# The place of VectorE's second addition in a step of an attention loop: behind the reduction, or between product and weighting

## The chip, the cores and the metric

One NeuronCore of a Trainium2 chip runs the whole program in one launch. The metric is the device time of that launch in microseconds (us). TensorE (PE) does the matmuls, VectorE (DVE), ScalarE (ACT) and GpSimd (POOL) the rest; SP issues most DMAs. Each engine works off its own queue in order; between engines there are only semaphores.

## The reference

A graph attention layer over 3125 nodes and 50000 edges, sorted by their source, and behind it a feed-forward layer. Cut to the attention, which the change touches:

```python
q, k, v = split(layernorm(x) @ Wqkv + bqkv)            # 16 heads of 8, 8 and 16
ke = k[t] + (edge_attr @ Wk_rpe + bk_rpe)               # per edge: s source, t target
qe = q[s] * 8 ** -0.5 + (edge_attr @ Wq_rpe + bq_rpe)
compat = einsum('ehd,ehd->eh', qe, ke)
attn = segment_softmax(compat, s)                       # over the edges of a source
x = x + segment_sum(v[t] * attn, s)                     # a row of 256 per node
```

The feed-forward layer then keeps the best 1561 rows by a router, runs 256 to 1024 to 256 with GELU, and adds.

## The kernel before, in words

`order_edges` (not touched) sorts the edges into tiles of 128 whose sources all lie in one bucket of 128 nodes. `attend` runs over them, `feed_forward` follows. `attend` takes 440 tiles in 110 batches of 4; four batches are a chunk (16 tiles), 28 chunks in all. Each engine runs the same list of steps, one for each batch, b = 0 to 3 within a chunk (`all_steps`, L796): three chunks are written out, seven turns of a loop with three chunks each follow, then the rest and eight steps more in which the last batches drain. In one step the engines work on different batches:

- GpSimd gathers key and value rows of a batch (four indirect DMAs, L882) into a ring of 12 batches, `kv_ring`. It may fill a place once VectorE's weighting of the batch 12 earlier is done (L879). SP loads records and query blocks.
- TensorE (L1144) makes, in this order: the transposes of one-hot matrices (L1187), the first sums (`sums(range(0, 1))`, L1189), transposes of the edge attributes (L1204), keys and queries of the next batch from attributes into `ps_qk` (L1212) and the gathered keys (L1216), the second sums (L1219), and the query matmuls (L1230). A sum (L1157) multiplies the one-hot matrix of two tiles with their weighted values and leaves a block of 128 nodes by 272 in one of three PSUM banks `ps_z`, taken in turn. So sum number j needs the addition of number j-3 to be done: the first sums of a step need the second addition of VectorE's step before, the second sums the first addition of the same step (L1155). L1212 writes the bank that VectorE's product reads, and waits for the product of the same step (L1210).
- VectorE (L1071) in each step: the first addition `add_sums(0)` (L1083, `acc += ps_z`, at a bucket whose number is loaded into a register), the product of keys and queries (L1105), the weighting of the batch six steps back (`weigh`, L1090, 1024 columns), the reduction to scores (L1120), the second addition `add_sums(1)` (L1125). In step b=2 the weighting stands behind the second addition, as its weights are made only then.
- The softmax maximum of a chunk goes through VectorE in between: b=0 has two scans (L1020, L1024) and `part_values`, b=1 has `carries` ahead of the product, which waits for TensorE's L1180, and `full_maxima` (L1042) between weighting and reduction, with two scans (L1048, L1050) and the subtraction that releases ScalarE's exponential `weight_rows` (L965). b=2 has `factors`, b=3 `rescale_carried`.
- ScalarE (L902) makes `node_rows` (L923), one-hot matrices, `attr_rows`, the keys' copy and, once a chunk, `weight_rows` (L965) and the copy of the transposed weights (L936), which VectorE's weighting of b=2 waits for.

The order of the work is written out by hand: each engine executes its list as it stands, and each wait holds up all that is behind it on its engine. An addition waits for the one before it (`added`, L1081) and for its sums (L1082).

Of the kernel before, what the change touches and what calls it, by code (L numbers as in the profile page):

```python
# [656 lines left out]
def attend(nc, c, x_in, records, kv_rows):  # L657
# [7 lines left out]
    with ExitStack() as ctx:  # L665
# [57 lines left out]
        def side(which, tiles=slice(0, BATCH)):  # L723
            return P_qk[:].rearrange("p (t s d) -> p t s d", t=BATCH, s=2)[:, tiles, which]
# [55 lines left out]
        def batch(n, cyc, p, b, d):  # L780

            q = p + (b + d) // NBATCH
            return n * NBATCH + (b + d), n + (b + d) // NBATCH, cyc + q // RING, q % RING, (b + d) % NBATCH

        def bank(q, b, k):

            return P_z[(2 * (q * NBATCH + b) + k) % 3][0:BN, 0:ACCW]

        def exists(number, total=TOTAL):
            return not isinstance(number, int) or 0 <= number < total  # L790
# [26 lines left out]
        def buckets(engine, first_tile, count):  # L817
            _, regs = nc.values_load_multi_w_load_instructions(
                gt[0:1, bass.ds(first_tile, count)], engines=[engine], min_val=0, max_val=NB - 1,
                skip_runtime_bounds_check_because="counted from 0 and clamped to NB - 1 where it is made")  # L820
            return regs
# [148 lines left out]
        def _(dve):  # L970
# [47 lines left out]
            def scan_forward(m):  # L1018
                dve.wait_ge(rows_ready, m + 1)
                counted(nc.vector.tensor_tensor_scan(run[:, 0], changes[:, 0:W], P_max[:, 0:W], BIG, ALU.add, ALU.min))  # L1020

            def scan_backward(m):
                after(m, 1)
                counted(nc.vector.tensor_tensor_scan(run[:, 1, ::-1], changes[:, W:0:-1], run[:, 0, ::-1], BIG, ALU.add, ALU.min))  # L1024

            def part_values(m):
                after(m, 2)
                counted(nc.vector.tensor_tensor(end_values[:], part_of[:], run[:, 1, 0:W:W - 1].unsqueeze(2).broadcast_to([128, 2, PARTS]), ALU.mult))

            def carries(m):  # L1030
                dve.wait_ge(ends_gathered, m + 1)
                dve.wait_ge(pen_ready, m + 1)
                after(m, 3)
                counted(nc.vector.tensor_tensor_scan(chain_f[:, 1:PARTS + 1], pen[:, 0], P_max[0:HEADS, W + PARTS:W + 2 * PARTS], chain_f[:, 0:1], ALU.add, ALU.min))
                counted(nc.vector.tensor_tensor_scan(chain_b[:, ::-1], pen[:, 1, ::-1], P_max[0:HEADS, W:W + PARTS][:, ::-1], BIG, ALU.add, ALU.min))
                after(m, 5)
                counted(nc.vector.tensor_tensor(carry_heads[:, 0], chain_f[:, 0:PARTS], pen[:, 2], ALU.add))
                counted(nc.vector.tensor_tensor(carry_heads[:, 1, 0:PARTS - 1], chain_b[:, 1:PARTS], pen[:, 2, 1:PARTS], ALU.add))
                after(m, 6)
                counted(nc.vector.tensor_copy(chain_f[:, 0:1], chain_f[:, PARTS:PARTS + 1]))  # L1040

            def full_maxima(m):  # L1042
                dve.wait_ge(carry_spread, m + 1)
                counted(nc.vector.tensor_tensor(carry_parts[:], part_of[:], P_max[:, W + 2 * PARTS:W + 4 * PARTS].rearrange("p (j k) -> p j k", k=PARTS), ALU.mult))
                after(m, 9)
                counted(nc.vector.tensor_reduce(carry[:], carry_parts[:], AX.X, ALU.add))
                after(m, 10)
                counted(nc.vector.tensor_tensor_scan(run[:, 2], changes[:, 0:W], P_max[:, 0:W], carry[:, 0:1], ALU.add, ALU.min))  # L1048
                after(m, 11)
                counted(nc.vector.tensor_tensor_scan(run[:, 3, ::-1], changes[:, W:0:-1], run[:, 2, ::-1], carry[:, 1:2], ALU.add, ALU.min))  # L1050
                after(m, 12)
                dve.wait_ge(exp_ready, m + 1)
                nc.vector.tensor_tensor(shifted[:, 0:W], P_max[:, 0:W], run[:, 3], ALU.subtract)

                nc.vector.tensor_tensor(shifted[0:HEADS, W:W + 1], carry[0:HEADS, 0:1], run[0:HEADS, 3, 0:1], ALU.subtract).then_inc(shifted_ready, 1)

            def factors(m):
                dve.wait_ge(exp_ready, m + 2)
                counted(nc.vector.scalar_tensor_tensor(factor[:], ident[0:HEADS, 0:HEADS], weight_rows[0:HEADS, W:W + 1], ident[0:HEADS, 0:HEADS], ALU.mult, ALU.subtract))
# [11 lines left out]
            def step(n, cyc, p, b):  # L1071
                m = n - 1
                B, g, rg, pg, bb = batch(n, cyc, p, b, 0)
                Z, gz, rz, pz, bz = batch(n, cyc, p, b, -ADD_LAG)
                V, gv, rv, pv, bv = batch(n, cyc, p, b, -WEIGH_LAG)
                maxima = exists(m, NSC)

                def add_sums(k):
                    if exists(Z):
                        a = acc[:, bass.ds(regs[2 * k], 1), :].rearrange("p a d -> p (a d)")  # L1080
                        dve.wait_ge(added, Z * BATCH + (2 * k + 2 * BATCH))  # L1081
                        dve.wait_ge(sums_ready, Z * BATCH + (RING * SC + 2 * k + 2))  # L1082
                        nc.vector.tensor_tensor(a, a, bank(pz, bz, k), ALU.add).then_inc(added, 2)  # L1083

                def weigh():
                    if exists(V):
                        tiles = slice(bv * BATCH, (bv + 1) * BATCH)
                        dve.wait_ge(weights_ready, gv + 1)
                        dve.wait_ge(sums_ready, V * BATCH + (RING * SC - BATCH))
                        nc.vector.tensor_tensor(weighted[:, bv % 2, :, :, 0:HEAD_V],  # L1090
                                                kv[:, pv, tiles, QK:KV].rearrange("p t (h d) -> p t h d", d=HEAD_V),
                                                P_weights[:, bv * BATCH * HEADS:(bv + 1) * BATCH * HEADS].rearrange("p (t h) -> p t h", h=HEADS).unsqueeze(3).broadcast_to([128, BATCH, HEADS, HEAD_V]),
                                                ALU.mult).then_inc(weighted_ready, 1)

                if exists(Z):
                    regs = buckets(DVE_ENGINE, Z * BATCH, BATCH)
                    dve.wait_ge(acc_rescaled, gz + 1)
                add_sums(0)
                if b == 1 and maxima:
                    carries(m)  # L1100
                if exists(B):
                    dve.wait_ge(keys_ready, B + 2)
                    dve.wait_ge(q_ready, B + 3)
                    dve.wait_ge(score_ready, B + (NBATCH + 1))
                    nc.vector.tensor_tensor(product[:].rearrange("p (t d) -> p t d", d=QK), keys[:, bb % 2].rearrange("p (t d) -> p t d", d=QK),  # L1105
                                            side(0), ALU.mult).then_inc(product_ready, 1)
                if b != 2:
                    weigh()
                if b == 0 and maxima:
                    scan_forward(m)  # L1110
                if b == 1 and maxima:
                    full_maxima(m)
                if b == 2 and maxima:
                    factors(m)
                if exists(B):
                    dve.wait_ge(product_ready, B + 2)

                    dve.wait_ge(rows_transposed, n + 1)
                    k0 = bb * BATCH // PT
                    nc.vector.tensor_reduce(score[:, pg, :, k0:k0 + BATCH // PT, :].rearrange("p i k h -> p k i h"),  # L1120
                                            product[:].rearrange("p (k i h d) -> p k i h d", i=PT, h=HEADS, d=HEAD_QK), AX.X, ALU.add).then_inc(score_ready, 1)
                if b == 0 and maxima:
                    scan_backward(m)
                    part_values(m)
                add_sums(1)  # L1125
                if b == 2:
                    weigh()
                if isinstance(n, int) and n == 0 and b == 2:
                    chain_structure()
                if b == 3 and maxima:  # L1130
                    rescale_carried(m, (p - 1) % RING)

            all_steps(dve, step)

        @block.tensor
# [442 lines left out]
```

## Time and profile before

| | us |
|---|---|
| median of 3 runs | 1417.13 (1416.05 to 1422.75) |
| the profiled execution's own time | 1421.73 |
| its span, first to last instruction | 1420.0 |
| busy: PE matmul / DVE / ACT / POOL | 1198.3 / 1069.5 / 659.3 / 808.8 |
| steady part of the attention loop | about 640 to 1165 us of the span |
| last gather / last addition of the attention | 1155.8 / 1209.5 |

The profile of one execution is read by its spans: how long each engine was busy, how long it stood idle ahead of an instruction, and whose end released it. PE is a matmul, PEld a weight load, which runs beside matmuls. Matmuls of one line that follow each other are merged into one row (x4), and their duration covers the group.

### The profile page before, as it was taken

How to read it: one execution, taken by the hardware profiler on the slowest of the kernel's cores; microseconds unless marked ns; L12 is line 12 of the kernel's file. 1: busy time of each engine (PE TensorE's matmuls, PEld its weight loads, DVE VectorE, ACT ScalarE, POOL GpSimd, SP SyncE). 2: the span in 40 equal slices, each digit the busy share in tenths (PEclk: the TensorE clock that was granted, in tenths of full speed). 3: DMA queues.
4: the chain of work that ended last, by engine and by line, in shares of the span. 5: the costliest groups of instructions: out<-in, count | busy, mean ns of one | idle time of the engine just before them, and what ended most of it. 6: DMA issues, size and time to landing. Idle time of an engine off the chain costs nothing. (4 is left out here: it accounts for less than half of the span.)

```text
span 1420.0 us, 31047 instructions
## 1 busy us (share of the span) xinstructions
PE 1198.3 (84%) x8087; PEld 957.3 (67%) x8087; DVE 1069.5 (75%) x3295; ACT 659.3 (46%) x1692; POOL 808.8 (57%) x851
## 2 busy tenths in 40 slices
PE   5687887787788787279999999999999998699996
PEld 5576665666566665157777777777777776477775
DVE  9676676667667666337888888888888888875998
ACT  0222232223222222258777777777777772333331
POOL 0077777777777777577777777777777740000000
PEclk9856655656565555569999999999999998799998
DMA  9310110111011011578777777777777792301002
GB/s 215 103 36 29 35 35 28 35 35 34 29 35 34 29 34 36 136 212 222 210 215 219 203 214 215 196 224 215 205 209 218 200 145 78 80 1 47 1 0 91
DMA packets 149185, 161.19 MB, mean 114 GB/s; under 512 B 77494, under 2 KB 126214, under 8 KB 148886
## 3 DMA queue, kind: packets, MB, share of 16 engines
q0 software_dynamic: 40704, 98.60, 25.7%
q1 hardware_dynamic: 104542, 57.69, 14.9%
q10 hardware_dynamic: 3896, 4.37, 1.1%
q8 instruction: 21, 0.34, 0.1%
q14 instruction: 22, 0.18, 0.0%
HBM read 117.02 MB, written 23.43 MB: 99 GB/s over the span
## 5 line engine op out<-in xcount | busy, mean ns | idle before, releaser
L882 POOL DMA_INDIRECT kv_ring<-kv_rows,rec x440 | 421.3, 957 | 156.7 <-issue 133.0
L446 POOL DMA_INDIRECT edge_records<-record,slot x392 | 384.0, 980 | 140.0 <-issue 134.6
L1157 PE MATMUL ps_z<-weighted,onehot 128*128 128x272 f32 x880 | 248.4, 406 | 28.4 <-DVE acc L1083 28.3
L1157 PEld LDWEIGHTS ps_z<-weighted,onehot 128*128 128x128 f32 x880 | 160.3, 193 | 57.7 <-DVE acc L1083 22.3
L638 PEld LDWEIGHTS ps_a<-running,low_rows 128*128 128x128 f32 x784 | 142.3, 276 | 33.3 <-issue 33.3
L638 PE MATMUL ps_a<-running,low_rows 128*128 128x25 f32 x784 | 140.6, 337 | 9.8 <-issue 9.7
L930 ACT ACTIVATE distance<-iota_row,rec 128x128 f32<-128x128 f32 x440 | 139.2, 390 | 0.4 <-DMA rec<-edge_records 0.4
L1090 DVE TENSOR_TENSOR weighted<-kv_ring,ps_weights 128x1024 f32<-128x1024 f32 x110 | 133.3, 1212 | 5.0 <-ACT weights L936 5.0
L1216 PE MATMUL ps_qk<-kv_ring,ident 128*128 128x256 f32 x440 | 117.9, 391 | 3.4 <-DMA kv_ring<-kv_rows,rec 3.4
L628 PE MATMUL ps_a<-ident_bf,low_b 128*128 128x128 bf16 x392 | 94.1, 290 | 30.5 <-DVE same_before L551 30.5
L1083 DVE TENSOR_TENSOR acc<-acc,ps_z 128x272 f32 x220 | 94.4, 429 | 33.1 <-PE ps_z L1157 21.3
L1105 DVE TENSOR_TENSOR product<-keys,ps_qk 128x512 f32<-128x512 f32 x110 | 75.4, 686 | 53.5 <-PE ps_qk L1230 43.7
L551 DVE SCALAR_TENSOR_TENSOR same_before<-ps_a,src_f,below 128x128 f32<-128x128 f32 x392 | 113.1, 344 | 0.1
L1230 PEld LDWEIGHTS ps_qk<-q_pair,node_rows 128*128 128x128 bf16 x1320 | 78.0, 99 | 39.2 <-issue 39.1
L470 ACT ACTIVATE record<-attr_sb 128x432 bf16 (+1 forms) x49 | 27.6, 563 | 160.5 <-SPq L421 158.5
L1230 PE MATMUL ps_qk<-q_pair,node_rows 128*128 128x128 bf16 x1320 | 94.3, 222 | 5.5 <-ACT keys L946 5.5
L615 PE MATMUL ps_a<-ident_bf,low_hot_b 128*128 128x128 bf16 x392 | 48.3, 299 | 54.9 <-DVE high_hot_b L527 54.9
L629 PE MATMUL ps_a<-ident_bf,whole_b 128*128 128x128 bf16 x392 | 94.4, 286 | 0.0
L946 ACT ACTIVATE keys<-ps_qk 128x512 f32<-128x512 f32 x110 | 65.7, 597 | 61.8 <-PE ps_qk L1216 61.5
L1533 PE MATMUL ps_y<-kv_ring,hidden 128*128 128x256 f32 x400 | 90.7, 385 | 2.2 <-ACT hidden L1369 2.0
L509 DVE SCALAR_TENSOR_TENSOR q_whole<-ps_a,bq_scaled 128x128 f32<-128x128 f32 x25 | 7.3, 292 | 113.0 <-PE ps_a L649 113.0
L1523 PE MATMUL ps_h<-ff_normed_t,kv_ring 128*128 128x320 f32 (+1 forms) x320 | 90.0, 443 | 0.9 <-issue 0.9
(221 smaller groups left out, 2331.1 us busy)
## 6 DMA issues: line engine op xcount, KB each, us to landing
q_pair<-q_sb SPq DMA_DIRECT2D x220, 96.0 KB
rec<-edge_records SPq DMA_DIRECT2D x28, 480.0 KB, 6.0
kv_ring<-kv_rows,rec POOLq DMA_INDIRECT x440
edge_records<-record,slot POOLq DMA_INDIRECT x392, 2.2
kv_rows<-kv_out SPq DMA_DIRECT2D x25, 192.0 KB
x_sb<-in_x_dram ACTq DMA_DIRECT2D x1, 3072.0 KB
attr_sb<-in_edge_attr_dram SPq DMA_DIRECT2D x1, 2646.0 KB
out_dram<-kv_ring SPq DMA_DIRECT2D x4, 640.0 KB
```

What stands on the lines that cost most here:

```text
L446: nc.gpsimd.indirect_dma_start(out=records, out_offset=bass.IndirectOffsetOnAxis(ap=slot[:, u, k:k + 1], axis=0), in_=record[:, u, k, :], ...
L551: last = nc.vector.scalar_tensor_tensor(same_before[:, k], S0[k // 4][0:EP, (k % 4) * EP:(k % 4 + 1) * EP], src_f[:, bass.ds(n * HALF + k, ...
L628: nc.tensor.matmul(to, low_b[:, bass.ds(n * HALF + k, 1)].broadcast_to([EP, 128]), ident_b[:], start=True, stop=False)
L629: last = nc.tensor.matmul(to, whole_b[:, bass.ds(n * HALF + k, 1)].broadcast_to([EP, 128]), ident_b[:], start=False, stop=True)
L638: last = nc.tensor.matmul(L0[0:EP, k * NB:(k + 1) * NB], low_rows[:, u, k], before, start=True, stop=True)
L882: nc.gpsimd.indirect_dma_start(out=kv[:, u, t, :], out_offset=None, in_=kv_rows, in_offset=bass.IndirectOffsetOnAxis(ap=rec[:, u, t, DST:D ...
L930: last = nc.scalar.activation(distance[:, t], iota[:, 0:BN], ACT.Abs, scale=-1.0, bias=rec[:, pa, ba * BATCH + t, LOW:LOW + 1])
L1083: nc.vector.tensor_tensor(a, a, bank(pz, bz, k), ALU.add).then_inc(added, 2)
L1090: nc.vector.tensor_tensor(weighted[:, bv % 2, :, :, 0:HEAD_V], kv[:, pv, tiles, QK:KV].rearrange("p t (h d) -> p t h d", d=HEAD_V), P_weig ...
L1157: last = nc.tensor.matmul(bank(pz, bz, k), onehot[:, pz, bz * BATCH + 2 * k + t], weighted[:, bz % 2, 2 * k + t].rearrange("p h d -> p (h ...
L1216: last = nc.tensor.matmul(side(1, slice(2 * i, 2 * i + 2)), ident[:], kv[:, pg, bb * BATCH + 2 * i:bb * BATCH + 2 * i + 2, 0:QK], start=Fa ...
L1230: last = nc.tensor.matmul(side(0)[:, k], node_rows[:, bb % 2, k * 128:(k + 1) * 128], q[:, j], start=False, stop=j == 2, skip_group_check= ...
```

## The change

In VectorE's step the second addition moves from behind the reduction (and behind the first chunk's scans, in step b=0) to the place right behind the product, ahead of the weighting. That holds for every step, in the steps written out and in the loop; waits, operands and the number of instructions stay as they are. In step b=2 the order becomes product, second addition, `factors`, reduction, weighting. In the last steps, which have no product, the two additions follow each other.

```diff
                     nc.vector.tensor_tensor(product[:].rearrange("p (t d) -> p t d", d=QK), keys[:, bb % 2].rearrange("p (t d) -> p t d", d=QK),
                                             side(0), ALU.mult).then_inc(product_ready, 1)
+                add_sums(1)
                 if b != 2:
                     weigh()
                 if b == 0 and maxima:
...
                 if b == 0 and maxima:
                     scan_backward(m)
                     part_values(m)
-                add_sums(1)
                 if b == 2:
                     weigh()
```

## Rows read from the trace of the kernel before

**Rows 1.** Engines' busy time in one chunk of the loop; columns as named in the first line.
```profile
core 0: us, PE busy (x) PEld busy (x) DVE busy (x) ACT busy (x) POOL busy (x), PEclk, DMA share, GB/s
...
682.00:702.90 20.90, 19.99 (x161) 16.14 (x161) 17.62 (x37) 16.07 (x43) 15.72 (x18) 1.00 0.81 222
```

**Rows 2.** Waits, 600 to 1150 us; columns as named in the first line.
```profile
engine line waited for: us in total, times, longest us
...
POOL kv_ring L882 <- DVE weighted L1090: 23.7, 40, 1.2
...
PE ps_z L1157 <- DVE acc L1083: 21.1, 24, 0.9
...
DVE acc L1083 <- DVE acc L1083: 6.2, 26, 0.4
...
PE ps_qk L1216 <- DMA kv_ring<-kv_rows,rec: 0.8, 1, 0.8
```

**Rows 3.** Timeline around steps b=1 and b=2 of one chunk, 900 to 923 us.
```profile
start us, us, engine line op out<-in xcount [idle before <-releaser]
...
907.35 0.69 DVE L1105 TENSOR_TENSOR product<-keys,ps_qk 128x512 f32<-128x512 f32 x1
...
907.96 1.21 DVE L1090 TENSOR_TENSOR weighted<-kv_ring,ps_weights 128x1024 f32<-128x1024 f32 x1
...
911.26 0.39 PE L1187 MATMUL ps_rows<-ident_b,onehot 128*128 128x128 bf16 x4
...
911.47 0.67 DVE L1120 TENSOR_REDUCE score<-product 128x64 f32<-128x512 f32 x1
911.57 0.42 ACT L965 ACTIVATE weight_rows<-shifted 128x257 f32<-128x257 f32 x1 [0.31 <-DVE shifted L1055]
911.90 0.58 ACT L923 ACTIVATE node_rows<-ps_rows 128x512 bf16<-128x512 bf16 x1
912.06 0.41 DVE L1083 TENSOR_TENSOR acc<-acc,ps_z 128x272 f32 x1
...
912.53 1.18 PE L1157 MATMUL ps_z<-weighted,onehot 128*128 128x272 f32 x4 [0.89 <-DVE acc L1083]
912.71 0.44 DVE L1083 TENSOR_TENSOR acc<-acc,ps_z 128x272 f32 x1 [0.23 <-DVE acc L1083]
913.06 0.68 DVE L1105 TENSOR_TENSOR product<-keys,ps_qk 128x512 f32<-128x512 f32 x1
...
913.66 0.35 PEld L1204 LDWEIGHTS ps_rows<-ident_b,rec 128*114 128x114 bf16 x4
...
913.94 0.37 PEld L1212 LDWEIGHTS ps_qk<-wstack,attr_rows 114*128 114x128 bf16 x4
...
915.88 0.42 DVE L1083 TENSOR_TENSOR acc<-acc,ps_z 128x272 f32 x1
```

**Rows 4.** Line 818, 910.5 to 913.2 us: duration ns min/median/max, first and last start.
```profile
L818 DVEq TENSOR_LOAD <-bucket_of_tile x1: 343/343/343, 911.6 to 911.6; - x1
```

**Rows 5.** Timeline of the first chunk, 618 to 664 us.
```profile
622.61 0.67 DVE L1105 TENSOR_TENSOR product<-keys,ps_qk 128x512 f32<-128x512 f32 x1
...
623.40 0.56 PEld L1212 LDWEIGHTS ps_qk<-wstack,attr_rows 114*128 114x128 bf16 x4 [0.40 <-issue]
```

**Rows 6.** Timeline behind the loop, 1161 to 1186 and 1186 to 1242 us.
```profile
1163.57 1.16 PE L1157 MATMUL ps_z<-weighted,onehot 128*128 128x272 f32 x4 [0.81 <-DVE acc L1083]
...
1183.11 0.42 ACT L965 ACTIVATE weight_rows<-shifted 128x257 f32<-128x257 f32 x1 [5.31 <-DVE shifted L1055]
...
1184.16 2.15 PE L1157 MATMUL ps_z<-weighted,onehot 128*128 128x272 f32 x4 [3.39 <-DVE acc L1083]
...
1186.10 0.63 PE L1198 MATMUL ps_weights<-ident,weight_rows 128*128 128x128 f32 x2
...
1187.19 1.22 DVE L1090 TENSOR_TENSOR weighted<-kv_ring,ps_weights 128x1024 f32<-128x1024 f32 x1 [1.97 <-ACT weights L936]
...
1200.09 2.15 PE L1157 MATMUL ps_z<-weighted,onehot 128*128 128x272 f32 x4 [2.48 <-DVE acc L1083]
```

**Rows 7.** Engines' busy time right behind the first long idle, as rows 1.
```profile
1184.10:1186.00 1.90, 1.84 (x4) 1.40 (x5) 1.01 (x3) 0.00 (x0) 0.00 (x0) 0.50 0.00 0
```

**Rows 8.** Groups of instructions, 600 to 1150 us: busy us, mean ns, idle before.
```profile
L882 POOL DMA_INDIRECT kv_ring<-kv_rows,rec x425 | 406.9, 957 | 144.0 <-issue 120.3 <-DVE weighted L1090 23.7
```

## The prediction

> **What bounds the kernel now.** I began with the engine shares by stretch. In one chunk of the attention loop (four steps, 20.9 us) TensorE is busy 19.99 us, VectorE 17.62, ScalarE 16.07, at a granted clock of 1.00 [rows 1]. So TensorE sets the pace there, and of its time only about 0.9 us a chunk is idle. The list of waits says where that 0.9 us is: the first sums of a step (L1157) wait for an addition on VectorE, 24 times between 600 and 1150 us, 21.1 us in total, or 0.88 us each; no other wait of the matmuls comes near, and the gathered rows are waited for once, for 0.8 us [rows 2].
>
> The timeline of one chunk shows which step it is [rows 3]. The reader is to see three queues. VectorE in step b=1 starts its product at 907.35 and runs without a pause through weighting (907.96), the scans of `full_maxima` (their end releases ScalarE at 911.57) and the reduction (911.47); only then, at 912.06, comes the second addition, the one that the diff moves. TensorE has finished the transposes of step b=2 at 911.65 and then stands until 912.53, just behind the end of that addition at 912.47. In the steps b=0, b=2 and b=3 VectorE has fewer instructions, its second addition is done before TensorE asks for the bank, and no such wait is in the list.
>
> **What the addition waits for.** Its sums were made by TensorE in the step before, ahead of the matmuls with the queries on which the product waits. So right behind the product it finds everything ready: no wait is created where it is put. What is queued behind it on VectorE is weighting, scans and reduction, and those are late by one slot. No DMA, no SP instruction and no GpSimd instruction moves; only GpSimd's wait for the weighting is touched (last rival).
>
> **The cost, step b=1 to b=2.** Nothing is removed or added, 110 of these additions change places; where steps have slack (b=0, 2, 3) I cost this at nothing, covered by VectorE's idle time before its product (it waits there for the query matmuls) and, if that cover went, it would cost one slot of 0.35 us.
> - Slot of an addition in an unbroken row: 912.71 to 913.06, start to start, 0.35 us. So weighting, scans, the release of ScalarE and the reduction come 0.35 later [rows 3].
> - Behind the reduction the slot from 912.06 to 912.71 goes: 0.65 us. It is longer than 0.35 because the two additions stand next to each other and the second waits for the first, 0.23 us idle [rows 3]; that wait occurs 26 times, 6.2 us in total [rows 2]. In the new order a whole product or reduction lies between two additions. The register load for the bucket (0.34 us at 911.6 [rows 4]) comes about 0.2 later, and still ends beside the reduction, with nearly nothing to spare: I give it 0.04.
> - So the product of step b=2 starts 0.65 - 0.35 - 0.04 = 0.26 earlier, at 912.80, and ends at 913.48 (0.68 long).
> - TensorE no longer waits at L1157. Its sums could start 0.89 us earlier. What is late next? First ScalarE: `weight_rows` ends at 911.57 + 0.42 + 0.35 = 912.34, `node_rows` at 911.90 + 0.58 + 0.35 = 912.83; L1204 needs the latter, and L1212 loads its weights 0.28 behind L1204, near 913.15. Second VectorE: L1212 writes the bank that the product of b=2 reads, and must wait for 913.48. In the one case where the trace shows this wait, the product ended at 623.28 and the weights were loaded at 623.40, 0.12 later [rows 5]. So L1212 loads at 913.60 instead of 913.94 [rows 3]: 0.34 us gained. The wait of 0.89 becomes one of about 0.5 at L1212; most of the gap moves and does not go.
> - Bounds: at the least nothing of the 0.23 is saved, gain 0.34 - 0.23 = 0.11 (it doesn't go below nothing: even then 0.65 - 0.23 = 0.42 leaves the row in front of the product and only 0.35 comes in); at the most the release takes 0.06, as from 912.47 to 912.53, and the load costs nothing: 0.44. I take 0.34, nearest to rows of the same instructions.
> - From L1212 to the next chunk's L1180, the only thing by which VectorE's row of b=1 begins, all is TensorE's own work, so the gain is kept. With the wait at 1163.57 [rows 6] there are 25: 25 x 0.34 = 8.5 us (2.8 to 11).
>
> A rule that speaks against the 0.23: the Trainium skill, "VectorE: DVE Perf Modes", section "The DRAIN you can't avoid", says that after each op the pipe empties before the next starts, and that a semaphore behind every copy cost nothing extra in a row of eight. By that rule two neighbouring additions pay nothing for their wait and the change saves none of it; the sum would be rival 2's. The trace disagrees: the pair stands 0.23 us apart, where weighting starts before the product's recorded end (907.96 against 908.04).
>
> **The tail.** Past the last product (from 1178 us) the same order leaves TensorE idle for 3.39 us before 1184.16 and 2.48 before 1200.09, while its sums wait for the moved addition behind the scans; a group of four matmuls then takes 2.15 us instead of 1.16 [rows 6], at a granted clock of 0.50 [rows 7]. In the new order these sums run beside the scans. The transposes of the weights then wait for `weight_rows` alone: 1183.11 + 0.35 + 0.42 = 1183.88. From their start to that of the weighting it is 1.09 (1186.10 to 1187.19), so weighting starts near 1185.0 instead of 1187.19: some 2.1 us. The second time the idle is 2.48 and not 3.39, and I take the same share of it, 1.5 us. Against it, with no product between them the two additions of a tail step now stand side by side: 0.2 us in each of about five steps that lie on the path, and in the step between the two idles the weighting is one slot later for the scan behind it. I take 3.6 - 1.1 = 2.5 us, with ends of -1 (eight steps pay 0.2, the scans were the path anyhow) and 4.
>
> **Sum**: 8.5 + 2.5 = 11.0 us. The profiled execution took 1421.73 (span 1420.0, 1.73 around it), so it would take 1410.7. It lies 4.6 us (0.3%) above the median of the runs, 1417.13; the same 11.0 off the median gives 1406.1, and I forecast 1406.
>
> **Rivals.**
> 1. *The wait goes altogether.* If the product of b=2 were not late next, TensorE would get back 0.88 x 25 = 22 us, with the tail 24.5: 1392.6. For it: the sums' wait is the one large idle of TensorE. Against it: the product's end at 913.74 stands only 0.2 before L1212 at 913.94, so L1212 can't load at 913.15.
> 2. *The gap between neighbouring additions stays* (something else than the neighbour makes it: register operations or the drain). Then the chunk gains 0.11, 2.8 us in all, with a tail of 2: 1412.3, within 0.5%. For it: each pair of additions needs its bucket numbers loaded into registers [rows 4]. Against it: in b=3 the first addition, at 915.88, stands right behind a weighting and shows no idle [rows 3].
> 3. *GpSimd becomes the bound, slower.* Weighting frees the ring slots for GpSimd's gathers, and it is 0.35 later in three steps of four. Price: if the gathers set the pace, 0.35 a chunk, 25 x 0.35 = 8.8, less a tail of 1: 1425. For it: GpSimd's gathers and the gaps between them fill the whole stretch (406.9 + 144.0 of 550 us) [rows 8], 23.7 of it waiting for weighting [rows 2]. It decides once a chunk of TensorE falls under 16 gathers of 0.957 + (144.0 - 23.7) / 425 = 1.24, or 19.8 us. Against it: a chunk goes from 20.9 to 20.6 only, and the matmuls waited for gathered rows only once [rows 2].
>
> That the change doesn't reach TensorE at all is excluded by the wait's end, 0.06 behind this addition.
>
> **How the numbers follow.** About 0.5%, 7 us, is what a measurement of this kernel can tell from no change. Forecast (gain of 7 to 15): 0.62. Rival 1: 0.08. Rival 2, with all other ways to a small gain: 0.22. Rival 3: 0.08. Faster by over 0.5%: 0.62 + 0.08 = 0.70; within: 0.22; slower: 0.08. The forecast's own bounds are 11 + 4 = 15 and 2.8 - 1 = 2 us of gain, 1402 to 1415; the upper end takes in rival 2. Below I go part of the way to rival 1, to 1397, and leave out its rest and rival 3, hardly more than 0.15.
>
> **What would show it.** Right: in the new profile L1157 has no wait for an addition; L1212 waits for the product, some 0.5 us, about 25 times; a chunk is 20.5 to 20.6 us long; no idle stands before the first addition of b=2; the tail's idle of 3.39 is broken up. The forecast is wrong if L1212 waits under 0.2 (rival 1), if the 0.23 stands before another addition and L1212 waits 0.7 (rival 2), or if L1216 waits for gathered rows in each chunk (rival 3).

## The result and the profile after

The changed kernel takes 1404.61 us (median of 4 runs, 1402.65 to 1408.64) against 1417.38 for the kernel before on the same chip: ratio 0.9899, 95% interval 0.9874 to 0.9924. The forecast was 1406, faster. The profiled execution took 1408.64 us with a span of 1406.9, 13.1 us below the span before.

One chunk of the loop (columns as in rows 1) takes 20.44 us instead of 20.9 [rows 1]; over 24 chunks the mean is 20.51 instead of 20.95, from the table below.

```profile
682.46:702.90 20.44, 20.24 (x160) 16.04 (x161) 17.45 (x38) 15.91 (x43) 15.41 (x17) 1.00 0.81 224
```

The list of waits of the new kernel, 600 to 1150 us, answers to [rows 2]:

```profile
DVE acc L1083 <- PE ps_z L1157: 26.9, 45, 1.0
...
PEld ps_qk L1212 <- issue: 7.9, 25, 0.4
...
POOL kv_ring L882 <- DVE weighted L1090: 9.1, 30, 0.3
...
PE ps_qk L1212 <- DVE product L1105: 5.1, 25, 0.2
```

The line "PE ps_z L1157 <- DVE acc" with its 21.1 us is gone, and so is "DVE acc <- DVE acc" with 6.2. In their place L1212 waits for the product, 25 times 0.20 us. GpSimd waits less for the weighting (9.1 us, before 23.7), not more, and L1216 waits for gathered rows only once, 0.4 us at its weight load.

The timeline of the same steps b=1 and b=2 in the new kernel, 900 to 923 us, answers to [rows 3]:

```profile
901.95 0.11 PEld L1180 LDWEIGHTS ps_max<-end_values,head_of 128*16 128x16 f32 x2
...
902.99 0.69 DVE L1105 TENSOR_TENSOR product<-keys,ps_qk 128x512 f32<-128x512 f32 x1
...
903.60 0.43 DVE L1083 TENSOR_TENSOR acc<-acc,ps_z 128x272 f32 x1
...
903.94 1.21 DVE L1090 TENSOR_TENSOR weighted<-kv_ring,ps_weights 128x1024 f32<-128x1024 f32 x1
...
905.48 0.75 DVE L1048 TENSOR_TENSOR_SCAN run<-changes,carry,ps_max 128x256 f32<-128x256 f32 x1
...
906.26 0.75 DVE L1050 TENSOR_TENSOR_SCAN run<-changes,carry,run 128x256 f32<-128x256 f32 x1
...
906.90 0.39 PE L1187 MATMUL ps_rows<-ident_b,onehot 128*128 128x128 bf16 x4
...
907.12 1.14 PE L1157 MATMUL ps_z<-weighted,onehot 128*128 128x272 f32 x4
...
907.45 0.67 DVE L1121 TENSOR_REDUCE score<-product 128x64 f32<-128x512 f32 x1
...
908.04 0.41 DVE L1083 TENSOR_TENSOR acc<-acc,ps_z 128x272 f32 x1
908.18 0.20 PEld L1198 LDWEIGHTS ps_weights<-ident,weight_rows 128*128 128x128 f32 x2 [0.35 <-issue]
...
908.39 0.67 DVE L1105 TENSOR_TENSOR product<-keys,ps_qk 128x512 f32<-128x512 f32 x1
908.57 0.29 PEld L1204 LDWEIGHTS ps_rows<-ident_b,rec 128*114 128x114 bf16 x4 [0.19 <-issue]
...
909.17 0.34 PEld L1212 LDWEIGHTS ps_qk<-wstack,attr_rows 114*128 114x128 bf16 x4 [0.31 <-issue]
909.21 0.60 PE L1212 MATMUL ps_qk<-wstack,attr_rows 114*128 114x256 bf16 x4 [0.20 <-DVE product L1105]
...
915.60 0.47 DVE L1069 TENSOR_TENSOR acc<-acc,rescale 128x272 f32 x1 [0.23 <-DVE rescale L1064]
```

Read it from L1180, which starts VectorE's row in both kernels (906.31 before, 901.95 now). The moved addition stands at 903.60 in a slot of 0.34 us. The sums (907.12) start right behind the transposes at 906.90, while VectorE is still at `full_maxima`, and wait for nothing. Reduction, addition and product (907.45, 908.04, 908.39) follow each other with no idle; from reduction to product it is 0.94 us, before it was 1.59. The product of b=2 starts 6.44 behind L1180, before 6.75. L1212's weights load 7.22 behind it, before 7.63: that is 0.41 us, most of what a chunk gained. In nearly every chunk of the loop the two distances are 7.23 and 7.63. From L1212 to the next L1180 most chunks take 13.21 us instead of 13.24, and every third some 0.3 more in both kernels.

The last steps, behind the loop, answer to [rows 6]:

```profile
1173.16 0.42 ACT L965 ACTIVATE weight_rows<-shifted 128x257 f32<-128x257 f32 x1 [5.65 <-DVE shifted L1055]
...
1173.64 0.44 PE L1198 MATMUL ps_weights<-ident,weight_rows 128*128 128x128 f32 x2 [1.63 <-ACT weight_rows L965]
...
1174.22 1.16 PE L1157 MATMUL ps_z<-weighted,onehot 128*128 128x272 f32 x4
...
1174.71 1.20 DVE L1090 TENSOR_TENSOR weighted<-kv_ring,ps_weights 128x1024 f32<-128x1024 f32 x1
```

The idle of 3.39 us is down to 1.63 in front of L1198, the group of four sums takes 1.16 us and not 2.15, and weighting follows `weight_rows` after 1.55 us instead of 4.08. That the group takes 1.16 us is the clock and not the order. In a second trace of the same kernel ("changed, again" below) the idle is the same and the group takes 2.15 us as before:

```profile
1172.11 0.62 PE L1198 MATMUL ps_weights<-ident,weight_rows 128*128 128x128 f32 x2 [1.64 <-ACT weight_rows L965]
...
1172.69 2.15 PE L1157 MATMUL ps_z<-weighted,onehot 128*128 128x272 f32 x4
```

The granted clock was 0.52 from 1172.08 to 1175.48 us there, and 1.00 from 1173.60 to 1177.00 us in the first trace.

For the comparison of kernels I cut each trace at three marks: the weight load for the transposes of `weight_rows` in the third chunk, the same in the last chunk of steps with full work (24 chunks later), and the first transposes of the feed-forward part. The stretches "loop" and "end" between them don't contain the ordering of the edges ahead of them, whose end moved by up to 7 us from trace to trace. Each row is one trace; "both" is the first addition of b=2 behind the product together with the filler rows apart. "Ratio" is to the kernel before on the same chip.

| kernel | loop | end | ratio (95%) |
|---|---|---|---|
| before | 502.78 | 55.87 | |
| changed | 492.23 | 53.44 | 0.9899 (0.9874 to 0.9924) |
| only b=1 | 492.14 | 56.94 | 0.9898 (0.9856 to 0.9940) |
| all but b=1 | 502.61 | 55.81 | 0.9996 (0.9980 to 1.0012) |
| b=1 ahead of the reduction | 492.25 | 58.05 | 0.9925 (0.9904 to 0.9946) |
| first addition of b=2 behind the product | 487.26 | 55.84 | 0.9870 (0.9838 to 0.9903) |
| spare slot in b=2 | 500.27 | 53.47 | 0.9985 (0.9974 to 0.9996) |
| spare slot in b=3 | 492.23 | 53.79 | 0.9924 (0.9901 to 0.9948) |
| filler rows apart | 492.24 | 54.35 | 0.9922 (0.9900 to 0.9943) |
| both | 487.39 | 53.21 | 0.9883 (0.9866 to 0.9900) |
| changed, again | 492.25 | 54.62 | 0.9895 (0.9871 to 0.9920) |
| both, again | 487.21 | 53.10 | 0.9884 (0.9863 to 0.9906) |
| last steps only | 502.62 | 53.10 | 0.9988 (0.9971 to 1.0004) |

So between these two traces the change brings 10.55 us in the loop and 2.43 at the end, 12.98 of the 13.1 by which the span fell. The loop is firm: the second trace of the changed kernel differs by 0.02. The end is not: it differs by 1.18, so the gain there is 1.25 or 2.43. The clock in the 16 us behind the weights' transposes was 0.79 in the one and 1.00 in the other.

### The profile page after: what moved, and what is told of

The parts are those of the page before. It is cut to its first block and busy times, and to the rows that moved or that the text cites. A ratio compares the mean times of both kernels' runs of the same rounds, so it can differ in the third digit from the quotient of the medians.

```text
span 1406.9 us, 31047 instructions
## 1 busy us (share of the span) xinstructions
PE 1193.1 (85%) x8087; PEld 946.6 (67%) x8087; DVE 1065.1 (76%) x3295; ACT 655.8 (47%) x1692; POOL 808.7 (57%) x851
## 5 line engine op out<-in xcount | busy, mean ns | idle before, releaser
L1157 PE MATMUL ps_z<-weighted,onehot 128*128 128x272 f32 x880 | 243.8, 400 | 1.7 <-DVE weighted L1090 1.3
L1157 PEld LDWEIGHTS ps_z<-weighted,onehot 128*128 128x128 f32 x880 | 158.2, 190 | 26.6 <-DVE weighted L1090 2.7
L638 PEld LDWEIGHTS ps_a<-running,low_rows 128*128 128x128 f32 x784 | 138.9, 270 | 30.9 <-issue 30.9
L638 PE MATMUL ps_a<-running,low_rows 128*128 128x25 f32 x784 | 137.7, 333 | 9.8 <-issue 9.7
L1216 PE MATMUL ps_qk<-kv_ring,ident 128*128 128x256 f32 x440 | 118.8, 394 | 3.4 <-DMA kv_ring<-kv_rows,rec 3.4
```

Source lines behind the costliest of these rows:

```text
L638: last = nc.tensor.matmul(L0[0:EP, k * NB:(k + 1) * NB], low_rows[:, u, k], before, start=True, stop=True)
L1157: last = nc.tensor.matmul(bank(pz, bz, k), onehot[:, pz, bz * BATCH + 2 * k + t], weighted[:, bz % 2, 2 * k + t].rearrange("p h d -> p (h ...
L1216: last = nc.tensor.matmul(side(1, slice(2 * i, 2 * i + 2)), ident[:], kv[:, pg, bb * BATCH + 2 * i:bb * BATCH + 2 * i + 2, 0:QK], start=Fa ...
```

## The experiments

**Which step pays?** Two halves of the change. First only the steps b=1:

```diff
-                add_sums(1)
+                if b == 1:
+                    add_sums(1)
...
+                if b != 1:
+                    add_sums(1)
```

> The second addition moves only in the steps b=1; in b=0, 2 and 3 it stays behind the reduction. My theory (the gain comes from b=1 alone, where the product of b=2 moves forward by 0.31 us): the loop keeps its 20.44 us a chunk, L1212 still waits 0.20 us for the product, and the time is that of the changed kernel, 12 to 14 us below the kernel before; the last steps, where three of four now have no two additions side by side, may give up to 1 us more. Rival (every step gives its share of the gain): a quarter to a half of it, 3 to 7 us.

Loop 492.14: the whole gain, and the changed kernel's L1212 (L1215 in this file) waits 0.20 us, 24 times. The end was expected up to 1 us shorter and is 3.5 us longer than the changed kernel's; the experiments with the filler rows deal with that. Then all steps but b=1:

> The reverse: the second addition moves in b=0, 2 and 3 and stays behind the reduction in b=1. My theory: L1157 waits 0.89 us for the addition again, 24 times, a chunk takes 20.87 us, and the time is that of the kernel before within 2 us. Rival (every step gives its share): 6 to 10 us below the kernel before.

Loop 502.61, ratio 0.9996: nothing. The wait is back (waits, 650 to 1140 us; lines of the file are shifted, L1160 is the sums' L1157):

```profile
PE ps_z L1160 <- DVE acc L1083: 20.2, 23, 0.9
```

The rival by which each step gives its share is out: the loop's gain is that of b=1 alone.

**Does the early start of the sums pay, or the parted additions?** In b=1 the addition stands behind the scans, ahead of the reduction:

```diff
-                add_sums(1)
+                if b != 1:
+                    add_sums(1)
...
                 if b == 1 and maxima:
                     full_maxima(m)
+                if b == 1:
+                    add_sums(1)
```

> As the changed kernel, but in b=1 the second addition stands behind the scans, just ahead of the reduction, so that weighting, scans and the release of ScalarE are not late. The two additions are still parted by the reduction. My theory (the product of b=2 is what L1212 waits for, and only the 0.23 to 0.31 us between neighbouring additions made it earlier): the sums wait again for this addition, but only some 0.3 us, L1212 still stands behind the product, and a chunk takes 20.4 to 20.5 us: same time as the changed kernel in the loop, within 2 us; in the last steps, where the sums wait behind the scans, up to 2 us are lost. Rival (what paid was that the sums start 0.9 us earlier): half of the gain is lost, 6 us above the changed kernel.

Timeline of one chunk, 905 to 912 us:

```profile
908.81 1.18 PE L1160 MATMUL ps_z<-weighted,onehot 128*128 128x272 f32 x4 [0.29 <-DVE acc L1083]
...
909.62 0.67 DVE L1105 TENSOR_TENSOR product<-keys,ps_qk 128x512 f32<-128x512 f32 x1
...
910.40 0.34 PEld L1215 LDWEIGHTS ps_qk<-wstack,attr_rows 114*128 114x128 bf16 x4
```

The sums wait again, 0.29 us, and the loop is just as long, 492.25. L1215 (L1212 of the changed kernel) loads 0.11 behind the product's end at 910.29, as it did at 909.17 behind 909.06. What pays in the loop is the product's earlier place, not the sums'. At the end, where the sums and not the product are late, this order loses, as expected: TensorE idles 2.79 and 2.56 us again. It loses more than the 2 us expected, 4.6 and 3.4 against the two traces of the changed kernel, 1.0 of it in a wait for a query block.

**Does this row of VectorE hold TensorE one for one?** One unused addition of constants, a slot of about 0.35 us, ahead of the product of b=2, and in a second kernel between product and addition of b=3:

```diff
+                    if b == 2:
+                        nc.vector.tensor_tensor(spare[:], ident[:, None, :].broadcast_to([128, 2, 128]), ones[:, None, :].broadcast_to([128, 2, 128]), ALU.add)
                     dve.wait_ge(keys_ready, B + 2)
```

> The changed kernel with one more VectorE instruction (an addition of constants over 256 columns, its result unused), ahead of the product in b=2, behind the first addition: it takes about 0.35 us of VectorE's row. My theory (what L1212 of b=2 waits for is the product at the end of this row): L1212's wait grows from 0.20 to about 0.5 us, a chunk takes 20.44 + 0.3 to 0.35 = 20.75 to 20.8 us, and the time is 8 to 9 us above the changed kernel. Rival (the path is TensorE's or ScalarE's, the wait at L1212 only a rest): under 0.1 us a chunk, up to 2.5 us in all.

> The same extra instruction in b=3, between the product and the second addition, so that addition, weighting and reduction of b=3 come 0.35 us later. My theory (b=3 has slack, and the gathers are not the pace): a chunk stays at 20.44 us and the time at that of the changed kernel within 2 us. Rival (GpSimd's gathers, released by the weighting, are the pace): some 0.3 us a chunk, 8 us. Rival 2 (the end of b=3 sets the start of b=0 through rescale): the matmuls of L1168 wait and the chunk grows by part of the 0.35.

In b=2 the slot costs 500.27 - 492.23 = 8.04 us over 24 chunks, 0.335 each, and the wait at L1215 grows from 0.20 to 0.54 in the mean (waits, 645 to 1215 us):

```profile
PE ps_qk L1215 <- DVE product L1108: 13.4, 25, 0.5
```

In b=3 it costs nothing in the loop (492.23), though it delays the weighting that frees places for the gathers: neither the gathers nor `rescale` set the pace here.

**What is late next?** The first addition of b=2 moves behind the product as well:

```diff
-                add_sums(0)
+                if b != 2:
+                    add_sums(0)
...
+                if b == 2:
+                    add_sums(0)
+                    if maxima:
+                        factors(m)
                 add_sums(1)
```

> As the changed kernel, but in b=2 the first addition stands behind the product and not ahead of it, with the small factors instruction between the two additions. It takes one slot of 0.35 us out of the row that ends in the product of b=2. My theory (this row is what holds L1212): the product of b=2 starts 0.35 earlier, L1212's wait of 0.20 goes, the transposes behind ScalarE's node_rows are late next, and a chunk falls to 20.1 to 20.25 us, 5 to 8 us below the changed kernel. Rival A (TensorE's own row or ScalarE's node_rows already holds L1212 as much as the product does): at most 0.1 us a chunk, 0 to 2 us. Rival B (GpSimd's 16 gathers become the pace near 20.0 us a chunk): the wait for gathered rows at L1216 appears in each chunk, and the gain stops there.

The loop falls by another 4.97 us, 0.21 a chunk, just under the 5 to 8 expected and above rival A. The end is 2.4 us longer. On the same chip the median is 1406.05 us and that of "only b=1" 1409.81, but the intervals of their ratios overlap. Timeline of one chunk, 900 to 913 us:

```profile
906.55 0.67 DVE L1124 TENSOR_REDUCE score<-product 128x64 f32<-128x512 f32 x1
...
907.25 0.69 DVE L1106 TENSOR_TENSOR product<-keys,ps_qk 128x512 f32<-128x512 f32 x1
907.28 0.20 PEld L1201 LDWEIGHTS ps_weights<-ident,weight_rows 128*128 128x128 f32 x2 [0.35 <-issue]
...
907.67 0.29 PEld L1207 LDWEIGHTS ps_rows<-ident_b,rec 128*114 128x114 bf16 x4 [0.19 <-issue]
...
908.06 0.34 PEld L1215 LDWEIGHTS ps_qk<-wstack,attr_rows 114*128 114x128 bf16 x4
```

The product starts 6.20 behind the chunk's L1183 (901.05), 0.24 earlier than in the changed kernel and not 0.35. The rest is in the reduction: the addition started 0.59 behind the reduction's start (907.45 to 908.04 above), the product, which waits for its result, stands 0.70 behind (906.55 to 907.25). L1215 follows the product by 0.12, stands 0.39 behind L1207 and has no idle before it, and the list of waits has none for the product any more. TensorE idles in front of L1201 and L1207 (0.35 and 0.19), so I take ScalarE's `weight_rows` and `node_rows` to be the next bound; no run tested that. L1219 waits for no gathered rows, so rival B didn't come.

**Why was the end longer?** The kernels "only b=1" and "first addition of b=2 behind the product" waited 2.1 and 2.3 us for query blocks in the last chunks. Their DMA engines are full there, at a low rate. The last tiles hold filler records, and all fillers name the same row for the gather. One edit gives them different rows (the counts that other engines wait for grow by one with it):

```diff
+                nc.gpsimd.iota(empty[:, :, DST].bitcast(I32), pattern=[[1, SPARE]], base=0, channel_multiplier=SPARE).then_inc(made, 1)
```

> The changed kernel; only the records that fill up buckets and the last tiles name rows 0 to 1791 of the key and value rows instead of row 0 alone. It asks why the transfers fill the DMA engines (share near 1.0 at 140 to 150 GB/s, against 0.78 at 215 GB/s before) in the last 40 us of the attention, where the kernel with the addition moved in b=1 alone waited 2.5 us for a query block. Theory (gathers of one same row are slow): the share stays near 0.8 to the end at 200 GB/s or more, and no wait for query blocks remains; time 0 to 2 us below the changed kernel. Rival (it is something else, such as the last records or the queue of query blocks): share and rate at the end as before, no change.

> The kernel with the first addition of b=2 behind the product, with the filler rows apart as well. Theory: its waits of 1.3 and 1.0 us for query blocks at the end of the attention go, the chunks keep 20.22 us, and the stretch from the third chunk to the feed-forward part is 6 to 8 us shorter than the changed kernel's; time 4 to 8 us below the changed kernel. Rival (the rate at the end doesn't depend on the rows): as the kernel without this edit.

Busy time 1130 to 1140 us, first in the changed kernel, then in the same with the filler rows apart (columns as rows 1; the last two are DMA share and GB/s):

```profile
1130.00:1140.00 10.00, 9.80 (x79) 7.84 (x78) 9.18 (x19) 7.92 (x23) 7.56 (x9) 1.00 0.96 141
```

```profile
1130.00:1140.00 10.00, 9.85 (x78) 8.04 (x78) 8.30 (x16) 7.78 (x22) 7.56 (x9) 1.00 0.69 198
```

The rate goes from 141 to 198 GB/s with less of the engines' time. For the order with b=2's first addition behind the product the same stretch goes from 142 to 199 GB/s, its waits of 2.3 us for query blocks are gone, and its end is 2.6 us shorter (53.21 against 55.84, and 53.10 in a second trace). For "only b=1" the edit wasn't run, and the clock was lower at its end too (0.83 from 1150 to 1160 us), so how much of its 3.5 us was the gathers stays open. On the changed kernel, which waited 0.3 us there, the edit gives nothing that shows.

**The end by itself.** The addition moves only in the steps of the last chunk and behind:

```diff
+                last = isinstance(n, int) and n >= NSC - 1
+                if last:
+                    add_sums(1)
```

> The second addition moves only in the steps of the last chunk and behind it (batch steps 108 to 117); the loop is that of the kernel before. My theory (two separate gains, 10 to 10.5 us in the loop and some 2.5 us in the last steps, where the sums and the transposes of the weights no longer wait behind the scans): chunks of 20.87 us with L1157 waiting 0.89 us, and from the last full chunk to the feed-forward part 53 to 54 us instead of 55.9; 2 to 3 us below the kernel before. Rival (the shorter tail came only from TensorE's clock happening to stay up): under 1 us.

Loop 502.62 as before, end 53.10 instead of 55.87: 2.8 us. The clock fell in this trace too (0.89 from 1183 to 1198 us), so the rival, a clock that happened to stay up, doesn't account for it. The interval of its ratio (to 1.0004) holds no change, so the runs' times alone don't show it, the trace does.

**The best order found**, beside the changed kernel on one chip:

> The changed kernel unaltered, beside the next kernel on one chip. Expected: 0.990 of the kernel before (0.988 to 0.992), 12.5 to 14 us; 20.44 us a chunk.

> The kernel with the first addition of b=2 behind the product and the filler rows apart, again, for its distance to the changed kernel on one chip. If its chunks of 20.22 us carry through: 4 to 6 us below the changed kernel, 0.985 to 0.988 of the kernel before. If the gain is lost elsewhere: within 2 us of the changed kernel.

The expectation failed: medians of 1403.6 and 1403.98 us, 0.4 apart, while the loop is 5.0 us and the end 1.5 us shorter. The profiled executions are 3.5 us apart, as the loop's first mark comes 3.4 us later. From the second to the third chunk the faster order took 24.5 us, the changed kernel 19.9; busy time of 640 to 650 us, the faster order first (third from the end is the granted clock):

```profile
640.00:650.00 10.00, 9.22 (x42) 6.96 (x41) 4.66 (x7) 5.12 (x14) 7.56 (x9) 0.50 0.72 198
```

```profile
640.00:650.00 10.00, 9.09 (x78) 7.41 (x79) 6.67 (x12) 8.11 (x24) 7.56 (x8) 1.00 0.79 211
```

The granted clock was 0.50 there, and TensorE did 42 matmuls instead of 78. In the earlier execution of the same order that stretch had 0.83. Whether the other executions lost their gain in this way isn't known, as only one of each was profiled; that this order is faster in the whole than the changed kernel stays open, that it is in the loop is shown twice (487.39 and 487.21).

## Why the prediction was right, and where it was off

- *TensorE sets the pace, and its one idle is the sums' wait in b=1.* Right for the change: of its two halves only the one that moves this addition shortens the loop.
- *No wait where the addition is put.* Right: it stands at 903.60 with no idle in front.
- *Slot of 0.35 in, 0.65 out.* Measured 0.34 and 0.65. The 0.23 between neighbours went altogether. I gave 0.04 to the register load; it cost nothing, as it begins 5.3 us behind L1180 in both kernels (now at 907.2, for 0.345 us, with the addition at 908.04) and not 0.2 later as I had it. The product came 0.31 earlier, not 0.26.
- *The product is late next, at L1212.* Right, and shown by the spare slot, 0.335 lost for 0.34 put in (912.93 to 913.27 in its trace). Mis-sized is the gain of a chunk: 0.34 forecast, 0.41 at L1212 and 10.55 / 24 = 0.44 in the mean, so 10.6 us and not 8.5. L1212's wait was forecast at 0.5 and is 0.20, on the very border of the "under 0.2" that I had set for rival 1; the gain of 10.55 and not 22 us, and the spare slot, decide against that rival. The rest of the gap is real but spread: from start to start of the matmuls, L1198 stands 0.07, L1204 0.17 and L1212 0.38 us further behind the one in front than before, 0.62 in all. I had used L1198 and L1204 for a bound and not counted them as waits.
- *The tail, 2.5 us.* Measured 2.43 and 1.25 in two traces of the changed kernel, and 2.8 alone, so the near hit is in part luck with the clock, on which the forecast put no term. In the first trace weighting came 1.7 us earlier, counted from the mark, and the second one another 0.9, with all costs in them; behind it 0.2 was lost. The 2.1, 1.5 and 1.1 can't be told apart any further; by its own words (five times 0.2 and a slot of 0.35) the last should have been 1.35.
- *Rival 1* (22 us): the wait didn't go altogether. *Rival 2*: the gap of 0.23 went once a reduction stood between the two additions, and the loop gained 10.55 and not 2.8 us. The Trainium skill, "VectorE: DVE Perf Modes", section "The DRAIN you can't avoid", says that each op waits for the pipe to empty and that in a row of eight copies a semaphore behind each cost nothing extra. The scans agree: L1050 waits for L1048 and starts 0.03 us behind its end (906.26 against 906.23). The additions, at an address from a register, don't. I had put the 0.23 down to the wait alone; the scans show that a wait for the neighbour is not enough to make it. *Rival 3*: GpSimd waited less, and the slot in b=3 delays the weighting further and costs nothing.
- *The sum*: 11.0 forecast, 12.8 by the medians, 13.1 by the spans. The median 1404.61 lies 1.4 us from the forecast.

## What to carry to other kernels

When a wait of the bounding engine is taken away, look at once for the release that comes next on its path, and price the gain up to there: here it was half of the wait. Look for pairs of neighbours on one engine that pay for their wait (here two additions at register addresses, 0.23 us, but not two scans); an independent instruction between them took it away. Time an order in stretches between marks of the trace, since what comes ahead of the loop, and the clock in its first chunks, moved by more than the gain of a second step.

## What the runs showed of the hardware

Gathers of one same row by many descriptors ran slowly: the DMA engines were busy 0.96 of the time at 141 GB/s, with rows apart 0.69 at 198, and TensorE waited up to 2.3 us in all for query blocks, which another queue loads.

On VectorE the second of two neighbouring additions, which waits for the first, stood 0.20 to 0.23 us behind it, and so did L1069 behind L1064 (0.23). Both are addressed by a register. The two scans, one waiting for the other and without a register, stood 0.03 apart. That the register address makes the difference is my reading; no run separates it.

TensorE's clock in the first chunks and behind idle times of 1.6 us is not the same from one kernel's trace to the next: at 640 to 650 us it was 0.50, 0.83 or 1.00 of full speed, and behind an idle of 1.63 or 1.64 us at the end it was 1.00 in one trace of the changed kernel and 0.52 in the other. 0.50 and 1.00 are its two levels, 1.2 and 2.4 GHz; what lies between is a mix of them. The Trainium skill, "TensorE: Matmul & The Clock Gate", section "Part 1: The HAM clock gate", says that how many matmuls run at the lower level differs between runs of one kernel; with 0.83 and 0.50 for two executions of the same order the traces agree.
